# Attention and mixture-of-experts block: keys and queries projected by one matmul each and laid out through a DRAM image

## The chip, the cores and the metric

The kernel runs on one NeuronCore of one Trainium2 chip. The metric is the device time of one execution in microseconds, and the median of the runs counts. One microsecond is written us.

## What is computed

The reference is one transformer block over 32 batches of 256 tokens with 128 features. Cut to what matters here:

```python
h = layernorm(x) * (1 + ca) + sa                      # modulated, per batch
q = (h @ Wq.T + bq).reshape(b, 16, 256, 8)            # a plain reshape of [256, 128] to 16 heads x 256 x 8
k = (h @ Wk.T + bk).reshape(b, 16, 256, 8)            # so head n holds tokens 16n .. 16n+15, 16 positions per token
v = (h @ Wv.T + bv).reshape(b, 16, 256, 8)
scores = where(mask, q @ k.T, 0) * 8 ** -0.5          # band of +-128 positions; outside it the score is 0, not -inf
out = softmax(scores) @ v
x = x + ga * out
h = layernorm(x) * (1 + cb) + sb
x = x + gb * moe(h)                                   # 8 experts, top 2, hidden 512, gelu
```

The reshape matters: position i of a head is token i // 16 and the block of eight features i % 16. Keys and queries thus have to be rearranged from "feature by token" to "eight features by position".

## The kernel before

It is written in engine blocks: one instruction stream each for SyncE (SP, which issues most DMAs), GpSimd (POOL), VectorE (DVE), ScalarE (ACT) and TensorE (PE). Each stream waits on semaphores by hand.

**Stages.** A setup stage, the attention stage, a stage of 72 expert steps (`expert_step`), and a closing stage that adds the two expert outputs. Only setup and attention are touched.

**Tiling of attention.** A chunk is two batches (512 tokens), and there are 16 chunks. A group is four heads of one batch, so a chunk has 8 groups and there are 128. Each engine's stream runs a function `slot(it, g)` for every group: the first 16 groups (`BODY`, two chunks) are unrolled, the next 96 are a loop of six iterations of 16 slots, then 16 and 15 more unrolled. Inside a slot, `s` is the slot's number within the chunk (0 to 7), `j` its number within the batch (0 to 3), `T` the chunk and `B` the batch. The pipeline is: scores of group G, then in slot G+1 the shift of queries, in slot G+2 shifted scores and exponentials, in slot G+3 the product with values, in slot G+4 the turning back.

**One slot.** PE computes the four heads' scores with the mask (L1365, L1368) into two alternating PSUM banks. DVE takes row maxima from them (`maxima`, L979) and then writes the negated maxima, the shift minimum, into `nshift` (L1040). PE in the next slot adds these to the queries (L1413, L1416), ACT copies the result (L1212), PE computes the shifted scores (L1377), ACT exponentiates (L1207), POOL clears two triangles of the probabilities (L640, L642), and PE multiplies with the values (L1398, `weigh_values`). POOL also copies the shift into `e_arg` (L632) once a slot. A batch's other work (residual, second layer norm, routing) is spread over the slots `j` on POOL, DVE and ACT, and POOL issues two row scatters in slots `j` = 1 and 2 (L656).

**The layout of keys and queries.** `k_pack` and `q_pack` hold, for each head of the group (32 partitions), 8 rows of the leading part, 8 rows of the other part and 8 rows again, so that float32r matmuls of one pass keep float32's precision; the 25th row (`SHIFT`) carries the shift, or ones for keys. `k_diag` is `k_pack` with each head's rows on a block of its own; four DMAs write it (`spread_k`, L472).

**Preparation of chunk T+1, during chunk T.** Slot 0: `tokens` (transposes, L1312), `modulate` (ACT, L1167), `values` (L1319 on PE, L783 on DVE). Then eight rounds of `project` (L1330 and L1335): keys in slots 1 to 4 (`KEY_SLOTS`), queries in slots 2, 3, 5 and 6 (`QUERY_SLOTS`). A round is a bf16 matmul for the bias and 16 float32 matmuls of 32 output rows and 128 columns, one for each of four feature blocks and four heads. ACT rounds its PSUM bank to float32r (`round_piece`, L1173) and DVE subtracts or keeps it and writes the result into its final place with a stride (`pack`, L799). The layer-norm statistics of chunk T+2 are made in slots 4 to 6 (`layer_*`). SP stores the values in slot 1, loads them back by head in slot 4 (L464) and issues `spread_k` in slot 5.

Of the kernel before, what the change touches and what calls it, by code (L numbers as in the profile page):

```python
# [5 lines left out]
P = 128  # L6
F32 = mybir.dt.float32
# [12 lines left out]
HG = 4  # L20
# [9 lines left out]
CQ = C // 4  # L30
# [89 lines left out]
def build(nc, x, wq, bq, wk, bk, wv, bv, w_gate, w1, b1, w2, b2, cond, wmod, out):  # L120
    with ExitStack() as ctx:
# [18 lines left out]
        x_mid = dram("x_mid", [NB, S, E])  # L140

# [20 lines left out]
        low_mask = sb("low_mask", [P, 2])  # L162
        quad = sb("quad", [P, 1])
        bias_ind = sb("bias_ind", [P, 4, P], BF16)


        w_slot = sb("w_slot", [P, 2, C, SLOT])
        wvT = sb("wvT", [P, E])
        experts = sb("experts", [P, NE, EXP])
        bias_lhs = sb("bias_lhs", [P, 2, CQ, P], BF16)  # L170
# [14 lines left out]
        rounded = sb("rounded", [P, 2, 4, P], F32R)  # L185
# [34 lines left out]
        x_new = sb("x_new", [P, 2, NBLK, E])  # L220
# [24 lines left out]
        expert_idi = sb("expert_idi", [P, NE], I32)  # L245
# [10 lines left out]
        pad_idi = sb("pad_idi", [P, NBLK], I32)  # L256
# [3 lines left out]
        step_idi = sb("step_idi", [P, STEPS], I32)  # L260
# [45 lines left out]
        s_bias = sem("s_bias")  # L306
# [10 lines left out]
        s_rq = sem("s_rq")  # L317
        s_rk = sem("s_rk")
# [83 lines left out]
        NLD = 6  # L402
# [26 lines left out]
        def _(sp):  # L429
            for n, w in enumerate((wk, wq, wv)):  # L430
                sp.dma_start(w_nat[:, n, :], w).then_inc(s_ld, 16)
            sp.dma_start(bv_all[:, :], bv.rearrange("(o e) -> o e", o=1).to_broadcast([P, E])).then_inc(s_ld, 16)
# [11 lines left out]
            for n, b in enumerate((bk, bq)):  # L444
                for a in range(3):
                    sp.dma_start(bias_row[4 * a:4 * a + 4, n, :, :],
                                 b.rearrange("(q c d) -> c q d", c=4, d=D)).then_inc(s_bias, 16)
# [1121 lines left out]
```

## Time and profile before

| | us |
|---|---|
| median of 3 runs | 1290.58 |
| the runs | 1287.94 to 1296.56 |
| the profiled execution's own time | 1292.85 |
| its span, first to last instruction | 1291.1 |
| attention stage, first score to last product of group 127 | about 61 to 912 |
| expert steps | about 960 to 1240 |

Share of the span busy: PE 88%, PE weight loads 69%, DVE 71%, ACT 55%, POOL 52%. Mean granted TensorE clock 0.957 of full speed. A profile row gives the busy time of a kind of instruction, the mean of one in ns, and the idle time of the engine before it with what ended it. Matmul durations overlap one another, so the length of a piece of PE work is read from the start of one instruction to the start of the next.

### The profile page before, as it was taken

The page shows a single profiled execution, that of the slowest core. Times are in us where ns is not written, and L with a number is a line of the kernel's source. Part 1 is how long each engine was busy: PE and PEld are TensorE (multiplying, and loading weights), DVE is VectorE, ACT ScalarE, POOL GpSimd, SP SyncE. Part 2 cuts the span into 40 slices and gives each one's busy share as a digit, 9 for nine tenths or more (in the row PEclk, how much of TensorE's full clock was granted, in tenths as well). Part 3 has the DMA queues.
Part 4 walks back from the last instruction along what each step waited for, and adds up shares of the span by engine and source line. Part 5 has one row for each costly group of instructions (what it writes and reads, how often), then busy time and mean ns, then how long its engine had stood idle before and what let it go on. Part 6 is the DMA issues. An engine that isn't in the chain of part 4 may idle for free. (4 is left out here: it accounts for less than half of the span.)

```text
span 1291.1 us, 38758 instructions
## 1 busy us (share of the span) xinstructions
PE 1134.5 (88%) x12098; PEld 888.0 (69%) x12098; DVE 914.1 (71%) x3054; ACT 714.3 (55%) x1779; POOL 673.3 (52%) x1015
## 2 busy tenths in 40 slices
PE   1599999989979989997997999999349999999977
PEld 0477777766767767776775777767238888888852
DVE  6677888968869886886987889878354555554525
ACT  1256766656656665665665666666324555555520
POOL 7013455546545564664555555566734555555530
PEclk9799999989989998998998999999769999999989
DMA  1337432313324132241423234221153222222238
GB/s 38 53 63 197 80 63 78 70 42 65 60 55 89 47 67 48 65 84 44 73 48 61 52 86 70 41 59 46 34 174 101 66 72 68 66 71 63 67 108 307
DMA packets 239652, 98.12 MB, mean 76 GB/s; under 512 B 142240, under 2 KB 227816, under 8 KB 239496
## 3 DMA queue, kind: packets, MB, share of 16 engines
q1 hardware_dynamic: 228488, 73.86, 27.2%
q0 software_dynamic: 8704, 17.97, 4.0%
q10 hardware_dynamic: 2304, 4.20, 0.8%
q8 instruction: 99, 1.62, 0.5%
q14 instruction: 57, 0.47, 0.1%
HBM read 47.50 MB, written 31.70 MB: 61 GB/s over the span
## 5 line engine op out<-in xcount | busy, mean ns | idle before, releaser
L640 POOL TENSOR_SCALAR_AFFINE_SELECT probs<-probs 128x512 f32<-128x512 f32 x128 | 81.5, 637 | 313.6 <-ACT probs L1207 313.6
L718 POOL DMA_INDIRECT y_token<-y_out,dest x144 | 157.5, 1093 | 140.4 <-issue 79.0
L979 DVE TENSOR_REDUCE row_max<-pS1b 128x2 f32<-128x512 f32 x256 | 174.4, 681 | 58.7 <-PE pS1b L1368 56.4
L979 DVE TENSOR_REDUCE row_max<-pS1a 128x2 f32<-128x512 f32 x256 | 175.3, 685 | 48.2 <-PE pS1a L1368 44.8
L1207 ACT ACTIVATE probs<-pS2b 128x512 f32<-128x512 f32 x256 | 154.2, 602 | 81.8 <-PE pS2b L1377 81.5
L1365 PE MATMUL pS1a<-k_diag,q_pack 128*128 128x256 f32 x512 | 129.6, 333 | 40.4 <-issue 27.6
L1207 ACT ACTIVATE probs<-pS2a 128x512 f32<-128x512 f32 x256 | 154.4, 603 | 2.6 <-PE pS2a L1377 1.8
L1530 PEld LDWEIGHTS pO<-w_ring,hidT 128*128 128x128 f32 x1152 | 135.8, 192 | 20.0 <-issue 19.2
L656 POOL DMA_INDIRECT x_expert<-h_rows,row_i x128 | 130.1, 1017 | 34.8 <-issue 34.5
L1530 PE MATMUL pO<-w_ring,hidT 128*128 128x128 f32 x1152 | 145.0, 279 | 2.7 <-DVE y_sum L1141 2.1
L1398 PE MATMUL pO<-probs,v_slot 128*32 128x256 f32 x2048 | 136.9, 385 | 0.0
L1377 PE MATMUL pS2b<-q_shift,k_diag 128*128 128x256 f32 x512 | 125.4, 326 | 1.0 <-ACT probs L1207 0.8
L1365 PEld LDWEIGHTS pS1a<-k_diag,q_pack 128*128 128x128 f32 x512 | 79.1, 195 | 67.8 <-issue 38.0
L1377 PE MATMUL pS2a<-q_shift,k_diag 128*128 128x256 f32 x512 | 122.4, 321 | 0.0
L1281 ACT ACTIVATE y_out<-y_sum,row_gate 128x128 f32<-128x128 f32 x144 | 50.0, 394 | 124.8 <-DVE y_sum L1141 124.8
L1365 PE MATMUL pS1b<-k_diag,q_pack 128*128 128x256 f32 x512 | 117.0, 310 | 1.3 <-DVE row_max L979 1.3
L1212 ACT ACTIVATE q_shift<-pB 128x256 fp32r<-128x256 f32 x128 | 49.2, 385 | 120.1 <-PE pB L1416 118.8
L1365 PEld LDWEIGHTS pS1b<-k_diag,q_pack 128*128 128x128 f32 x512 | 79.3, 192 | 42.2 <-issue 36.7
L1108 DVE COPY w_ring<-experts 128x1156 f32 x72 | 55.3, 768 | 51.0 <-PE pO L1530 42.7
L1377 PEld LDWEIGHTS pS2b<-q_shift,k_diag 128*128 128x128 f32 x512 | 80.2, 197 | 1.8 <-ACT probs L1207 1.8
L642 POOL TENSOR_SCALAR_AFFINE_SELECT probs<-probs 128x512 f32<-128x512 f32 x128 | 81.4, 636 | 0.0
L1398 PEld LDWEIGHTS pO<-probs,v_slot 128*32 128x32 f32 x2048 | 56.0, 109 | 36.5 <-issue 2.9
(235 smaller groups left out, 2644.4 us busy)
## 6 DMA issues: line engine op xcount, KB each, us to landing
k_diag<-k_pack SPq DMA_DIRECT2D x64, 256.0 KB
xs<-x_expert SPq DMA_DIRECT2D x72, 130.0 KB, 2.3
fin_y<-y_token SPq DMA_DIRECT2D x16, 512.0 KB, 5.9
x_in<-in_L_attn_x_dram SPq DMA_DIRECT2D x16, 256.0 KB, 3.3
v_rows<-xn SPq DMA_DIRECT2D x16, 256.0 KB, 2.3
v_slot<-v_rows SPq DMA_DIRECT2D x32, 128.0 KB, 6.6
x_res<-in_L_attn_x_dram SPq DMA_DIRECT2D x32, 128.0 KB
experts<-in_L_ffn_W_dram SPq DMA_DIRECT2D x16, 256.0 KB, 4.7
```

What stands on the lines that cost most here:

```text
L640: pool.affine_select(out=pr[:, :, P:2 * P], in_=pr[:, :, P:2 * P], compare_op=ALU.is_ge, fill=0.0, base=0, pattern=[[0, HG], [-1, P]], cha ...
L642: pool.affine_select(out=pr[:, :, 2 * P:3 * P], in_=pr[:, :, 2 * P:3 * P], compare_op=ALU.is_ge, fill=0.0, base=-1, pattern=[[0, HG], [1, P]],
L656: pool.indirect_dma_start(x_expert[:, :], bass.IndirectOffsetOnAxis(ap=row_i[:, b, k, e:e + 1], axis=0), h2_rows[:, b, e, k, :], None).the ...
L718: pool.indirect_dma_start(y_token[:, :], bass.IndirectOffsetOnAxis(ap=dest[:, (u - 1) % SU, k:k + 1], axis=0), y_out[:, (u - 1) % 2, k, :] ...
L979: dve.tensor_reduce(row_max[:, g % 2, h, :], pS1[h % 2][:, :].rearrange("p (k j) -> p k j", k=NBLK), AX_X, ALU.max).then_inc(s_red, 1)
L1108: dve.tensor_copy(w_ring[:, r, :], experts[:, bass.ds(e, 1), :].rearrange("p o n -> p (o n)")).then_inc(s_w, 1)
L1207: act.activation(probs[:, g % 2, h, :], pS2[h % 2][:, :], ACT.Exp).then_inc(s_exp, 1)
L1281: act.activation(y_out[:, q, k, :], y_sum[:, q, k, :], ACT.Copy, scale=row_gate[:, (u - 1) % SU, k:k + 1]).then_inc(s_yout, 1)
L1365: pe.matmul(pS1[h % 2][:, k * S:(k + 1) * S], q_pack[:, par, s, k * P:(k + 1) * P], k_diag[:, par, s, h, :], start=(k == 0), stop=False, s ...
L1377: last = pe.matmul(pS2[h % 2][:, k * S:(k + 1) * S], k_diag[:, g2 // CG, g2 % CG, h, k * P:(k + 1) * P], q_shift[:, g % 2, :], start=True, ...
L1398: last = pe.matmul(pO[SLOT * h:SLOT * h + SLOT, 0:S], v_slot[:, g3 // CG, k, g3 % CG, h, :], probs[:, (g - 3) % 2, h, k * S:(k + 1) * S], ...
L1530: last = pe.matmul(pO[:, k * E:(k + 1) * E], hidT[:, q, c, k * P:(k + 1) * P], w, start=(c == 0), stop=(c == HC - 1))
```

## The change

- **Projection.** `project` is one float32 matmul of 128 output rows and 512 columns for keys and one for queries. `w_dc` has its columns in the order (feature of the block, block). The bias is no longer a matmul: it is added per partition by ACT and DVE.
- **Two parts.** ACT writes `high` (rounded, with bias), DVE writes `low` = PSUM + bias - `high`. `low` shares its memory with `hT`, and `high` is one buffer for keys and queries.
- **DRAM image.** SP writes three parts (high, high, low or high, low, high) of 256 KB each into an image in DRAM, whose rows are the 128 rows of the packed layout (`write_image`). It then reads the image, 1 MB, into `stage` (`read_image`). Constant rows of the images are written once in setup, 1 MB each. POOL copies `stage` into `k_pack` or `q_pack` in four pieces of two groups, 128x512 each, reading with a stride of 512 bytes (`unpack`).
- **Timing.** Preparation is two chunks ahead: loads in slot 0, statistics in slots 1 to 3, tokens, modulation and values in slot 4, both projections in slot 5, `high` of keys in slot 5, `low` in 6, write of keys in 7, `high` of queries in 7, `low` in slot 0 of the next chunk with the read of keys and the write of queries, unpack of keys in slots 2 and 3, read of queries and `spread_k` in slot 4, unpack of queries in 5 and 6. Chunk 1 has a schedule of its own inside chunk 0 (`first`).
- **Shift minimum.** The copy into `e_arg` goes from POOL, once a slot, to DVE, once a batch. `nshift` has four buffers for it.
- **Memory.** `x_new` is `x_res`, which is loaded one batch later; several setup tensors move.

```diff
+            def project(u, n):
+                if n == 0:
+                    pe.wait_ge(s_hT, CB * (u + 1))
+                else:
+                    pe.wait_ge(s_v, u + 1)
+                pe.matmul(pP[n][:, :].rearrange("p (h g r) -> p h g r", h=HG, r=R), w_dc[:, n, :],
+                          hT[:, :].rearrange("p (g h r) -> p h g r", h=HG, r=R), start=True, stop=True).then_inc(s_pB if n else s_pA, 1)
...
+            def round_high(u, n):
+                act.wait_ge(s_pB if n else s_pA, 2 * u + 2)
+                if n == 1:
+                    act.wait_ge(s_img[0], 16 + 16 * PARTS * (u + 1))
+                    act.wait_ge(s_lo[0], u + 1)
...
+                act.activation(high[:, :, :, :].rearrange("p h g r -> p (h g r)"), pP[n][:, :], ACT.Identity,
+                               bias=bias_dc[:, n:n + 1]).then_inc(s_hi[n], 1)
...
+            def write_image(u, n):
+                apart(sp, s_hi[n], u + 1)
+                apart(sp, s_lo[n], u + 1)
+                apart(sp, s_img[n], 16 + 16 * PARTS * u)
+                apart(sp, s_stage[n], 16 * u)
+                for part in range(PARTS):
+                    piece = low if part == 1 + n else high
+                    sp.dma_start(images[n].rearrange("(h s) i -> h (s i)", h=HG)[:, part * D * S * CG:(part + 1) * D * S * CG]
+                                 .rearrange("h (p i) -> p h i", p=P),
+                                 piece[:, :, :, :].bitcast(F32).rearrange("p h g r -> p h (g r)")).then_inc(s_img[n], 16)
+
+            def read_image(u, n):
+                apart(sp, s_img[n], 16 + 16 * PARTS * (u + 1))
+                if n == 1:
+                    apart(sp, s_k, PIECES * (u + 1))
+                else:
+                    apart(sp, s_q, PIECES * u)
+                sp.dma_start(stage[:, :, :, :].bitcast(F32).rearrange("p c g r -> p (c g r)"), images[n]).then_inc(s_stage[n], 16)
...
+            def unpack(u, n, i, par):
+                apart(pool, s_stage[n], 16 * (u + 1))
...
+                dst = k_pack if n == 0 else q_pack[:, par, :, :]
+                pool.tensor_copy(dst[:, GP * i:GP * i + GP, :].rearrange("p g (r c) -> p g r c", r=R),
+                                 stage[:, :, GP * i:GP * i + GP, :].rearrange("p c g r -> p g r c")).then_inc(s_q if n else s_k, 1)
...
+            def remainder(u, n):
+                dve.wait_ge(s_hi[n], u + 1)
+                if n == 0:
+                    dve.wait_ge(s_pB, 2 * u + 2)
+                else:
+                    dve.wait_ge(s_img[0], 16 + 16 * PARTS * (u + 1))
+                dve.scalar_tensor_tensor(out=low.rearrange("p h g r -> p (h g r)"), in0=pP[n][:, :],
+                                         scalar=bias_dc[:, n:n + 1],
+                                         in1=high[:, :, :, :].bitcast(F32).rearrange("p h g r -> p (h g r)"),
+                                         op0=ALU.add, op1=ALU.subtract).then_inc(s_lo[n], 1)
...
 # SP, slot
+                if ahead and s == 5:
+                    store_v(T + 2)
+                if ahead and s == 7:
+                    write_image(T + 2, 0)
+                if soon and s == 0:
+                    read_image(T + 1, 0)
+                    write_image(T + 1, 1)
+                if soon and s == 4:
                     load_v(T + 1, 1 - par)
+                    read_image(T + 1, 1)
                     spread_k(T + 1, 1 - par)
...
 # POOL, slot, behind the two affine_select
+                if soon and s in (2, 3, 5, 6):
+                    for i in range(PIECES // 2):
+                        unpack(T + 1, s // 4, PIECES // 2 * (s in (3, 6)) + i, 1 - par)
+                if first and s in (5, 7):
+                    for i in range(PIECES):
+                        unpack(1, s // 6, i, 1)
...
 # DVE, slot, behind maxima(1)
+                if ahead and s == 6:
+                    remainder(T + 2, 0)
+                if soon and s == 0:
+                    remainder(T + 1, 1)
+                if j == 0 and live(B - 1, NB):
+                    dve.wait_ge(s_nm, GB * B)
+                    after(dve, s_f1, NBLK * (B - 2))
+                    dve.tensor_scalar(e_arg[:, (g // GB - 1) % 2, :].rearrange("p (g h k) -> p g k h", h=HG, k=NBLK),
+                                      nshift[:, :, :, :, SHIFT].bitcast(F32), 0.0, None, ALU.min).then_inc(s_earg, 1)
```

The eight `round_piece` of ACT, the eight `pack` of DVE and the eight rounds of `project` of each chunk go.

## Rows read from the trace of the kernel before

**Rows 1.** The page, part 1: busy us, share of the span, instructions.

```profile
PE 1134.5 (88%) x12098; PEld 888.0 (69%) x12098; DVE 914.1 (71%) x3054; ACT 714.3 (55%) x1779; POOL 673.3 (52%) x1015
```

**Rows 2.** Timeline of PE, L1413, once a slot: start us, us, what.

```profile
713.75 0.36 PE L1413 MATMUL pB<-q_pack,ident_r 128*128 128x256 f32 x1
765.68 0.36 PE L1413 MATMUL pB<-q_pack,ident_r 128*128 128x256 f32 x1
817.25 0.36 PE L1413 MATMUL pB<-q_pack,ident_r 128*128 128x256 f32 x1
862.85 0.39 PE L1413 MATMUL pB<-q_pack,ident_r 128*128 128x256 f32 x1 [0.41 <-DVE nshift L1040]
904.97 0.39 PE L1413 MATMUL pB<-q_pack,ident_r 128*128 128x256 f32 x1 [0.47 <-DVE nshift L1040]
```

**Rows 3.** Windows: stretch, us, PE, PEld, DVE, ACT, POOL busy, clock, DMA share, GB/s.

```profile
862.85:883.79 20.94, 19.48 (x180) 14.82 (x180) 16.99 (x60) 13.03 (x33) 13.71 (x24) 1.00 0.12 36
883.79:904.97 21.18, 19.07 (x177) 14.46 (x177) 16.93 (x60) 14.09 (x37) 16.06 (x28) 1.00 0.12 36
713.75:765.68 51.93, 49.69 (x637) 38.15 (x636) 44.38 (x149) 34.61 (x84) 30.74 (x53) 1.00 0.33 65
```

**Rows 4.** Timeline of PE, one round of projection and what follows it.

```profile
767.98 0.39 PE L1330 MATMUL pPa<-bias_ind,bias_lhs 128*128 128x512 bf16 x1
769.31 0.51 PE L1365 MATMUL pS1b<-k_diag,q_pack 128*128 128x256 f32 x2
```

**Rows 5.** Chain of waits in the closing stage: start us, us, what.

```profile
1284.86 1.73 PE pS1b L1540 x4
```

**Rows 6.** Waits in 862.85:904.97: who, for whom, us in total, times, longest.

```profile
PE pB L1413 <- DVE nshift L1040: 3.8, 7, 1.1
DVE row_max L979 <- PE pS1b L1368: 2.5, 4, 0.8
DVE logits L831 <- PE pO L1435: 1.6, 2, 0.9
DVE stats L807 <- POOL x_new L705: 1.5, 2, 1.0
DVE row_max L979 <- PE pS1a L1368: 1.2, 4, 0.4
```

**Rows 7.** Groups of instructions by form: count, busy us, mean ns, idle before.

```profile
L799 DVE SCALAR_TENSOR_TENSOR k_pack<-rounded,low_mask,pPa 128x512 fp32r<-128x512 f32 x64 | 71.9, 1123 | 3.6 <-ACT rounded L1173 3.1
L783 DVE TENSOR_TENSOR xn<-pPb,bv_all 128x512 f32<-128x512 f32 x16 | 11.1, 691 | 3.2 <-PE pPb L1319 2.8
L752 DVE BATCH_NORM_STATS2 stats<-x_in 128x6 f32<-128x128 f32 x64 | 13.6, 275 | 0.0
L102 DVE SCALAR_TENSOR_TENSOR r_tmp<-r_tmp,half_var 128x4 f32<-128x4 f32 x48 | 8.2, 171 | 1.7
L640 POOL TENSOR_SCALAR_AFFINE_SELECT probs<-probs 128x512 f32<-128x512 f32 x128 | 81.5, 637 | 313.6 <-ACT probs L1207 313.6
L701 POOL TENSOR_TENSOR h2f<-h2f,ga_all 128x256 f32<-128x256 f32 x32 | 23.4, 732 | 5.7 <-POOL h2f L696 3.4
L632 POOL TENSOR_SCALAR e_arg<-nshift 128x8 f32<-128x8 f32 x128 | 32.3, 252 | 49.9 <-DVE nshift L1040 46.8 <-issue 1.4
```

**Rows 8.** DMA queue of SP in 713.75:765.68: packets, MB, share of 16 engines.

```profile
q1 hardware_dynamic: 12032, 2.75, 29.4%
```

**Rows 9.** DMA issues of the whole run: KB each, us to landing.

```profile
v_rows<-xn SPq DMA_DIRECT2D x16, 256.0 KB, 2.3
fin_y<-y_token SPq DMA_DIRECT2D x16, 512.0 KB, 5.9
```

**Rows 10.** Timeline of the setup: start us, us, what, idle before.

```profile
7.93 12.48 DVE L742 TENSOR_SCALAR c_exp<-c_exp 128x128 f32<-128x128 f32 x1 [7.81 <-ACT c_exp L1161]
40.45 3.78 SPq L464 DMA_DIRECT2D v_slot<-v_rows  x2
60.93 0.76 PE L1365 MATMUL pS1a<-k_diag,q_pack 128*128 128x256 f32 x2 [7.78 <-DMA k_diag<-k_pack]
```

More of the change, by code:

```diff
@@ L29 @@
 C = S // R
-CQ = C // 4
 BODY = 2 * CG
@@ L443, in _ @@
             load_x_at(1, 1)
[L444 to L447, printed above, removed]
+            for n in range(2):
+                sp.wait_ge(s_const, n + 1)
+                sp.dma_start(images[1 - n], (q_pack[:, 0, :, :], stage[:, :, :, :])[n].bitcast(F32)).then_inc(s_img[1 - n], 16)
             sp.dma_start(b1_rows[:, :], b1.rearrange("x (c p) -> (x c) p", p=P)).then_inc(s_late, 16)
@@ L498, in slot @@
                 par = (g // CG) % 2
-                if s == 2 and live(T + 2, CHUNKS):
+                first = isinstance(it, int) and it == 0 and g < CG
+                ahead = live(T + 2, CHUNKS)
+                soon = live(T + 1, CHUNKS) and live(T, CHUNKS) and not first
+                if ahead and s == 0:
                     load_x_at(T + 2, par)
@@ L932, in _ @@
-            step(dve.tensor_copy(bias_part[:, 2, :, :, :], bias_rest[:, :, :, :]))
-            step(dve.tensor_scalar(bias_mine[:, 0, :, :, :], bias_part[:, 0, :, :, :], part_row[0:12, 0:1], None, ALU.mult))
-            for part in range(1, 3):
-                step(dve.scalar_tensor_tensor(out=bias_mine[:, part, :, :, :], in0=bias_part[:, part, :, :, :],
-                                              scalar=part_row[0:12, part:part + 1], in1=bias_mine[:, part - 1, :, :, :],
-                                              op0=ALU.mult, op1=ALU.add))
@@ L974, in slot @@
                 par = (g // CG) % 2
-                prep = live(T + 1, CHUNKS) and live(T, CHUNKS)
+                first = isinstance(it, int) and it == 0 and g < CG
+                ahead = live(T + 2, CHUNKS)
+                soon = live(T + 1, CHUNKS) and live(T, CHUNKS) and not first
                 def maxima(h):
@@ L1194, in slot @@
                 par = (g // CG) % 2
+                first = isinstance(it, int) and it == 0 and g < CG
+                ahead = live(T + 2, CHUNKS)
+                soon = live(T + 1, CHUNKS) and live(T, CHUNKS) and not first
                 B, j = GB * it + g // GB, g % GB
                 b = (g // GB) % 2
-                prep = live(T + 1, CHUNKS) and live(T, CHUNKS)
                 batch = GB * it + (g - 4) // GB
@@ L1356, in slot @@
                 par = (g // CG) % 2
-                prep = live(T + 1, CHUNKS) and live(T, CHUNKS)
+                first = isinstance(it, int) and it == 0 and g < CG
+                ahead = live(T + 2, CHUNKS)
+                soon = live(T + 1, CHUNKS) and live(T, CHUNKS) and not first
                 def scores(h):
@@ L1483, in slot @@
                     shifted_scores(3)
-                if prep and s == 0:
-                    values(T + 1)
-                if prep and s in QUERY_SLOTS:
-                    project(T + 1, 1, QUERY_SLOTS.index(s))
-                if s not in QUERY_SLOTS and s != 0:
+                if first and s == 0:
+                    values(1)
+                if first and s == 1:
+                    project(1, 1)
+                if ahead and s == 4:
+                    values(T + 2)
+                if ahead and s == 5:
+                    project(T + 2, 1)
+                if s not in (4, 5):
                     weigh_values()
```

280 lines of the change are left out of this document (131 added, 149 removed).

## The prediction

> **What bounds the kernel now.** I read the page first, for the shares: PE is busy 88% of the span and nothing else above 71% [rows 1]. That is an average over four stages, so I went to the timeline of PE and took the matmul that comes once a slot. From 713.75 to 765.68 a full chunk takes 51.93 us [rows 2]. In that window PE is busy 49.7 us, DVE 44.4, ACT 34.6, POOL 30.7, at full clock [rows 3]. So the attention stage is bound by PE, with DVE not far below: whatever leaves PE pays until DVE or a chain of waits takes over. The last chunk shows where that is. It prepares nothing, and its eight slots from 862.85 to 904.97 take 42.12 us, 5.3 a slot [rows 2, 3]. In it PE waits 3.8 us for the shift minimum, which DVE writes behind the fourth maximum [rows 6].
>
> **PE.** A round of projection costs the stretch from its bias matmul to the next score, 767.98 to 769.31: 1.33 us [rows 4]. Eight rounds are 10.6 us a chunk, and they go. What comes is two matmuls of 512 float32 columns. The closing stage has such ones: two of them in 1.73 us, 0.87 each [rows 5]. So 10.6 - 1.7 = 8.9 us of PE a chunk are freed, and PE alone would make the chunk 51.93 - 8.9 = 43.0 us. From the other side: the last chunk's 42.12 less its 3.8 of waits is 38.3, plus 1.7 for projection and about 1.4 for tokens and values (an estimate: values are again 512 columns, 0.87, and four transposes are shorter) is 41.4 us of PE without any wait.
>
> **DVE.** The last chunk tells how long DVE is occupied by a batch. Its waits there are 2.5 + 1.2 + 1.6 + 1.5 = 6.8 us [rows 6]; (42.12 - 6.8) / 2 = 17.7 us a batch. The change removes eight `pack` of 1.12 us and adds two `remainder`. The nearest row for one is the addition of 128x512 from PSUM, 0.69 us, the farthest `pack`'s 1.12, whose price is the strided write that `remainder` does not have [rows 7]. I take 0.7. The copy into `e_arg` adds 0.2 a batch. What matters is where the rest falls. The statistics of chunk T+2 now lie in slots 1 to 3: four of 0.27 [rows 7], four short ones, and a guess with three Newton rounds, 12 dependent instructions of 0.17 that follow each other at 0.2, so about 4 us, most of it in slot 2, which already has the routing of a batch. First half of the chunk: 17.7 + 0.7 + 0.2 + 3.9 = 22.5 us of DVE against 19.2 of PE. Second half: 17.7 + 0.7 (values) + 0.7 + 0.2 = 19.3 of DVE against 19.2 + 3.1 = 22.3 of PE. Two PSUM banks of scores let neither engine run a half chunk ahead, so the halves add: 22.5 + (22.3 + about 1.5 of the waits for the shift that the last chunk shows) = 46.3 us. The saving is 5.6 us a chunk, not 8.9: DVE takes 3.3 of it back.
>
> **ACT.** Eight copies go and two come, on an engine busy 34.6 of 51.9 [rows 3]. Worth nothing by itself; it is covered by PE. But ACT gets a wait: `high` of queries in slot 7 waits until the image of keys has landed, with the fourth exponential and the next slot's queries queued behind it.
>
> **POOL.** The 30.7 busy us of a chunk [rows 3] lose eight `e_arg` of 0.25 and gain eight `unpack` of 128x512. The trace has no such copy. From below: the triangle clearing of 128x512, one input, 0.64 us. From above: a two-input operation, 0.73 for 256 elements, so 1.46 for 512 [rows 7]. It is one-input, but with a stride; `pack` on DVE costs 1.12 / 0.69 = 1.6 times its unstrided neighbour. 0.64 x 1.6 = 1.0 us is what I take. POOL then has 30.7 - 2.0 + 8.0 = 36.7 busy us of 46.3 (40.4 at the upper price). In slots 2 and 3 it runs two or three us late, since slot 3 also has the batch's four large operations. The product with values that needs POOL's triangles comes at the end of the following slot, some 3 us of slack, so I book zero; without that cover it would be 2 us a chunk.
> The Trainium skill speaks against this copy (GPSIMD Engine Reference, Performance pitfalls for Q7 kernels): reads of SBUF with a step above 8 bytes cost about 2.9 instead of 1.9 cycles an element, which at 1.2 GHz makes 1.24 us. No row of before has the case; by that price POOL would be busy 38.6 us, still under the chunk, and the sum the same.
>
> **DMA.** SP's queue now moves 2.75 MB a chunk in 29.4% of 51.93 us, so 15.3 us at 180 GB/s [rows 8]. The images add three writes of 256 KB and one read of 1 MB, twice: 3.67 MB, 20 us at that rate. The 16 engines then work 35 of 46 us: no bound, but transfers will lengthen one another. A write of 256 KB lands in 2.3 us, so three take between 2.3 and 6.9; 512 KB lands in 5.9, so 1 MB takes 5.9 to 11.8 [rows 9]. I take 5.5 and 7. The tightest place is slot 6 to 7: `low` of keys is ready 0.45 into slot 6, ACT wants the keys' image landed about 0.65 into slot 7, 1.2 slots or 7 us later. It holds by about 1 us, so zero. Read of keys in slot 0, unpack from the end of slot 2: covered. Read of queries is issued behind the 3.8 us in which SP issues the values' load [rows 10] and behind POOL's unpack of keys, near 4.5; wanted at 6.2: covered at 7 us. SP's other waits are moved past nothing that PE needs within a slot. One batch later for `x_res` is harmless: it is needed three slots on.
>
> **Setup.** First score is now at 60.93, 7.8 us after PE ran out of work [rows 10]. Projection of chunk 0 gets shorter by the rounds, but then the trip is serial: values' load issued to about 45 (it ends at 44.2 now [rows 10]), write of keys landed 50, read landed 57, unpack 61, read of queries, since `stage` is one buffer, landed 68, first score 69. DVE also does a 128x2048 constant while POOL clears memory, and a DVE instruction on SBUF was held 12.48 us in that stretch [rows 10], so 2 to 3 us of shift are in those times. +8 us; between +4 and +12.
>
> **The sum**, against the profiled execution's 1292.85 (the median is 2.3 below): setup +8; chunk 0, with rounds gone but two preparations, -3; chunk 1, beside the expert weights' loads, -3; chunks 2 to 13, 12 x 5.6 = -67; chunk 14 goes from 6.5 a slot (817.25 to 862.85, seven slots [rows 2]) near the last one's 5.3, -7; chunk 15 and everything behind it, 0. Total -72: 1221, and 1219 on the median's basis. I say 1220.
>
> **Rivals.**
> - *Forecast*, half chunk by DVE, half by PE: 1220, own range 1205 to 1237. Chance 0.50.
> - *DVE does not bind*: statistics fit in its waits of slots 0 and 1. For it: DVE still waits up to 0.8 us at a time there [rows 6] and the extra `remainder` fills only part. Then 44.5 a chunk, 13 x 1.8 less: 1197. Chance 0.13.
> - *POOL is the bound*: unpack at 1.46 or more and slots 2 and 3 late by 4 us, so the product with values waits. For it: the stride; against: 5 us idle left. 48.8 a chunk: 13 x 2.5 more, 1253. Chance 0.15.
> - *ACT waits for the keys' image*: writes at their upper bound with other transfers between, 3 us each chunk. 1220 + 13 x 3 = 1259. Chance 0.12.
> - *Slower than before*: the read of queries lands late. It is issued together with the values' 32-byte pieces and the 1 MB of `k_diag`. If it takes the upper 11.8 us plus 5 for what shares the engines, it lands at 7.4 instead of 6.2, POOL stands in front of it with the next triangles and scatters behind, and 6.7 us a chunk pass to PE: 53.0 a chunk, 1220 + 13 x 6.7 = 1307. It decides from 5.6 us a chunk. For it: 35 of 46 us of DMA; against: POOL has slack there. Chance 0.10.
>
> **Numbers.** The range is 1197 to 1260: it leaves out the slower case and the edges. A change under 1% (13 us) is about what a measurement of this kernel cannot tell from none. Faster 0.86: the first four cases, less some for POOL and ACT together; within 1% 0.05; slower 0.09.
>
> **What would show it.** The once-a-slot matmul: a full chunk 46.3 us apart (44.5 or 48.8 in the rivals). PE's projection rows 0.87 each. DVE: waits of PE for `nshift` concentrated in slots 2 and 3, `remainder` near 0.7. POOL: `unpack` near 1.0, and whether L1398's place waits for the triangles. ACT: no wait in front of `high` of queries; a wait for an image there means the fourth case. POOL waiting for `stage` before unpacking queries means the last. First score near 69. The forecast is wrong if DVE is occupied under 17 us a batch or if any image lands later than its slot.

## The result, and the profile after

| | before | after |
|---|---|---|
| median us, four runs each | 1289.54 | 1388.03 |
| the runs | 1287.94 to 1296.56 | 1384.47 to 1396.31 |
| span of the profiled execution | 1291.1 | 1386.6 |
| mean granted TensorE clock | 0.957 | 0.882 |

The ratio is 1.076, 95% interval 1.070 to 1.081: the change makes the kernel 7.6% slower, and the prediction of 1220 us missed by 168. One of the six executions of e7 below, 1314.29 us, fell in a slower state of the chip and is left out of e7's figures. The page, part 1, of the kernel after (it answers to [rows 1]):

```profile
PE 1075.3 (78%) x7939; PEld 849.5 (61%) x7939; DVE 903.1 (65%) x2961; ACT 673.8 (49%) x1683; POOL 768.7 (55%) x1015
```

4,159 matmuls went, but PE's busy time fell by only 59 us and its share by ten points; no engine has more than PE's 78%. So something waits. The timeline of PE, the once-a-slot matmul (L1413 before, L1459 now; [rows 2]), at three chunk borders:

```profile
497.64 0.39 PE L1459 MATMUL pB<-q_pack,ident_r 128*128 128x256 f32 x1
562.61 0.39 PE L1459 MATMUL pB<-q_pack,ident_r 128*128 128x256 f32 x1
617.70 0.39 PE L1459 MATMUL pB<-q_pack,ident_r 128*128 128x256 f32 x1
```

The chunk from 562.61 takes 55.1 us, the one before it, at whose end the loop jumps back, 65.0. Before, these were 51.9 and 59.2. Over chunks 2 to 13 the mean chunk is (917.4 - 198.3) / 12 = 59.9 us against (817.25 - 162.84) / 12 = 54.5. Up to the last such matmul (904.97 before, 1001.85 now) the loss of 96.9 us splits into: setup 16.4 (the first such matmul at 83.47, was 67.1), chunk 0 19.7, chunk 1 -0.6, chunks 2 to 13 64.7, chunks 14 and 15 -3.2. The loop jumps back behind chunks 3, 5, 7, 9 and 11; the other chunks of the loop are called straight here. Of the 64.7 us, 50 come from 4.2 us in each of the twelve chunks, and 15 from the five back edges, each of which adds 9.3 us to its chunk instead of 6.4.

The windows of five slots of one chunk, and the sum of its eight (columns as in [rows 3]; slots 2, 3, 4, 6 and 7 in this order). A window runs from the once-a-slot matmul of its slot to that of the next slot, so PE's wait for `nshift` ahead of slot 3 stands at the end of window 2:

```profile
567.56:576.86 9.30, 5.14 (x47) 3.85 (x46) 8.56 (x37) 3.56 (x10) 6.76 (x8) 1.00 0.13 28
576.86:583.44 6.58, 6.58 (x50) 5.41 (x50) 6.08 (x29) 3.69 (x9) 1.66 (x3) 0.74 0.13 28
583.44:590.40 6.96, 5.72 (x55) 4.61 (x54) 5.27 (x10) 6.12 (x15) 6.13 (x11) 1.00 0.76 80
...
596.51:606.20 9.69, 5.14 (x49) 3.83 (x47) 8.63 (x23) 3.52 (x10) 9.04 (x11) 0.90 0.88 222
606.20:613.33 7.13, 7.13 (x50) 6.07 (x51) 4.74 (x22) 4.00 (x9) 1.77 (x3) 0.65 0.54 168
...
sum 55.09, PE 45.02 PEld 34.87 DVE 45.01 ACT 31.98 POOL 35.70; mean PE 5.63 PEld 4.36 DVE 5.63 ACT 4.00 POOL 4.46
```

Read it in two steps. In slots 2 and 6 PE works 5.1 us of 9.3 and 9.7 while DVE is busy nearly throughout: DVE sets their length. In slots 3 and 7, right behind, PE is busy all the time but at a clock of 0.74 and 0.65. And DVE's sum, 45.0, is higher than the 44.4 of before [rows 3], though eight `pack` of 1.1 us left it. The waits of PE in this chunk:

```profile
PE pB L1459 <- DVE nshift L1082: 8.2, 2, 4.5
PE pB L1504 <- ACT q_shift L1262: 1.2, 1, 1.2
PE pS1b L1411 <- DVE row_max L1012: 0.5, 1, 0.5
```

What DVE does in slot 6 ahead of `nshift`, from the timelines of DVE (first three) and POOL:

```profile
601.27 0.15 DVE L90 TENSOR_SCALAR half_var<-mean_var 128x2 f32<-128x2 f32 x1
601.46 0.67 DVE L92 TENSOR_SCALAR rstd<-half_var 128x2 int32<-128x2 int32 x1
602.17 3.17 DVE L94 TENSOR_SCALAR rstd<-rstd 128x2 int32<-128x2 int32 x1
...
602.12 0.65 POOL L694 TENSOR_SCALAR_AFFINE_SELECT probs<-probs 128x512 f32<-128x512 f32 x1
602.71 0.64 POOL L696 TENSOR_SCALAR_AFFINE_SELECT probs<-probs 128x512 f32<-128x512 f32 x1
603.29 2.01 POOL L676 CAST q_pack<-stage 128x512 fp32r<-128x512 f32 x2
```

Two elements a partition take DVE 3.17 us instead of 0.17, and it is free again at 605.3, when POOL's two triangles and two copies, back to back, are over. The fourth maximum and `nshift` stand behind it in DVE's queue, and PE waits for them. In slot 2 the two copies follow each other just as closely, yet there each hold ends with the one copy that is running, at 574.6 and 575.6:

```profile
573.66 0.96 DVE L94 TENSOR_SCALAR rstd<-rstd 128x2 int32<-128x2 int32 x1
574.72 0.90 DVE L103 SCALAR_TENSOR_TENSOR r_tmp<-r_tmp,half_var 128x4 f32<-128x4 f32 x1
...
573.56 2.03 POOL L676 CAST k_pack<-stage 128x512 fp32r<-128x512 f32 x2
```

So a hold can last as long as POOL's whole chain, but does not always. What decides between the two, no run settles. The same groups by form over the chunk, and the prices of the new operations:

```profile
L94 DVE TENSOR_SCALAR rstd<-rstd 128x2 int32<-128x2 int32 x2 | 4.1, 2065 | 0.1
L92 DVE TENSOR_SCALAR rstd<-half_var 128x2 int32<-128x2 int32 x2 | 1.2, 578 | 0.1
L861 DVE SCALAR_TENSOR_TENSOR hT<-pPa,bias_dc,high 128x512 fp32r<-128x512 f32 x1 | 0.7, 740 | 0.0
L676 POOL CAST q_pack<-stage 128x512 fp32r<-128x512 f32 x4 | 4.1, 1058 | 0.0
```

The prices of `remainder` and of the copy are those that were predicted; the held instructions are what was not. The Trainium skill has the rule (SBUF — State Buffer, Who interferes with whom): copies, casts and `tensor_scalar` of VectorE can take a port pair that it shares with GpSimd, and whoever comes second blocks for the other's whole instruction. The trace agrees in kind: `TENSOR_SCALAR` and casts are held (L92, L94, and L941 with up to 0.87 us instead of 0.16), while maxima read from PSUM never are (0.62 to 0.69 us in all steady chunks). In length it agrees in slot 2 only: in slot 6 the hold outlasted the instruction that was running by three more, and there the measurement decides. Two other kinds were held as well, L103 for 0.90 us and L954, a `TENSOR_TENSOR`, for 1.07, instead of 0.16 and 0.15.

### The profile page after: what moved, and what is told of

It is laid out like the page before. It is cut to its first block, busy times and chain, and to the rows that moved or that the text cites. A ratio compares the mean times of both kernels' runs of the same rounds, so it can differ in the third digit from the quotient of the medians.

```text
span 1386.6 us, 30484 instructions
## 1 busy us (share of the span) xinstructions
PE 1075.3 (78%) x7939; PEld 849.5 (61%) x7939; DVE 903.1 (65%) x2961; ACT 673.8 (49%) x1683; POOL 768.7 (55%) x1015
## 4 chain that ended last, share of the span: by engine, by line
PE 39%; issue 20%; DVE 17%; DMA 9%; POOL 8%; ACT 4%; DVEq 1%; SPq 1%; POOLq 1%; ACTq 0%
DMA y_token<-y_out,dest 6%; PE pO L1444 5%; DVE row_max L1012 4%; PE pS2a L1423 4%; PE pS1b L1411 4%; PE pS2b L1423 4%; PE pS1a L1411 3%; PE pB L1459 2%; PE pB L1504 2%; PE pO L1584 2%; PE pS1b L1414 2%; PE pB L1517 2%; PE pS1a L1414 1%; DMA fin_y<-y_token 1%; DVE stage L803 1%
## 5 line engine op out<-in xcount | busy, mean ns | idle before, releaser
L694 POOL TENSOR_SCALAR_AFFINE_SELECT probs<-probs 128x512 f32<-128x512 f32 x128 | 81.3, 635 | 322.3 <-ACT probs L1257 321.7
L1411 PE MATMUL pS1a<-k_diag,q_pack 128*128 128x256 f32 x512 | 142.8, 364 | 68.8 <-DMA k_diag<-k_pack 32.4
L1257 ACT ACTIVATE probs<-pS2b 128x512 f32<-128x512 f32 x256 | 154.1, 602 | 58.3 <-PE pS2b L1423 54.9
L1257 ACT ACTIVATE probs<-pS2a 128x512 f32<-128x512 f32 x256 | 153.3, 599 | 18.8 <-PE pS2a L1423 15.9
L1459 PE MATMUL pB<-q_pack,ident_r 128*128 128x256 f32 x128 | 53.9, 421 | 124.7 <-DVE nshift L1082 114.3
L1584 PEld LDWEIGHTS pO<-w_ring,hidT 128*128 128x128 f32 x1152 | 137.6, 193 | 19.7 <-issue 18.2
L1423 PE MATMUL pS2b<-q_shift,k_diag 128*128 128x256 f32 x512 | 138.9, 356 | 2.9 <-ACT probs L1257 1.2
L1423 PE MATMUL pS2a<-q_shift,k_diag 128*128 128x256 f32 x512 | 137.3, 354 | 0.0
L1411 PE MATMUL pS1b<-k_diag,q_pack 128*128 128x256 f32 x512 | 127.1, 334 | 6.1 <-DVE row_max L1012 5.7
L1459 PEld LDWEIGHTS pB<-q_pack,ident_r 128*128 128x128 f32 x128 | 27.6, 216 | 136.2 <-DVE nshift L1082 123.0
L1411 PEld LDWEIGHTS pS1b<-k_diag,q_pack 128*128 128x128 f32 x512 | 92.8, 222 | 26.4 <-DVE row_max L1012 13.7
L1423 PEld LDWEIGHTS pS2b<-q_shift,k_diag 128*128 128x128 f32 x512 | 90.8, 221 | 6.4 <-ACT probs L1257 6.0
L1423 PEld LDWEIGHTS pS2a<-q_shift,k_diag 128*128 128x128 f32 x512 | 93.9, 228 | 0.6 <-issue 0.4
```

What stands on the lines that cost most here:

```text
L694: pool.affine_select(out=pr[:, :, P:2 * P], in_=pr[:, :, P:2 * P], compare_op=ALU.is_ge, fill=0.0, base=0, pattern=[[0, HG], [-1, P]], cha ...
L1257: act.activation(probs[:, g % 2, h, :], pS2[h % 2][:, :], ACT.Exp).then_inc(s_exp, 1)
L1411: pe.matmul(pS1[h % 2][:, k * S:(k + 1) * S], q_pack[:, par, s, k * P:(k + 1) * P], k_diag[:, par, s, h, :], start=(k == 0), stop=False, s ...
L1423: last = pe.matmul(pS2[h % 2][:, k * S:(k + 1) * S], k_diag[:, g2 // CG, g2 % CG, h, k * P:(k + 1) * P], q_shift[:, g % 2, :], start=True, ...
L1459: pe.matmul(pB[:, 0:S], ident_r[:, :], q_pack[:, g1 // CG, g1 % CG, :], start=True, stop=False, skip_group_check=True)
L1584: last = pe.matmul(pO[:, k * E:(k + 1) * E], hidT[:, q, c, k * P:(k + 1) * P], w, start=(c == 0), stop=(c == HC - 1))
```

## Experiments

Columns of the table: median us; interval of the ratio to before; then, from the starts of the once-a-slot matmul, the mean of chunks 2 to 13, chunk 8 (straight) and chunk 9 (with the loop's back edge at its end).

| kernel | us | ratio | mean | chunk 8 | chunk 9 |
|---|---|---|---|---|---|
| before | 1290 | 1 | 54.5 | 51.9 | 58.3 |
| after | 1388.0 | 1.070 to 1.081 | 59.9 | 55.1 | 66.1 |
| e1_unpack_act | 1352.8 | 1.047 to 1.052 | 57.4 | 52.9 | 63.2 |
| e2_unpack_sixteenth | 1304.0 | 1.009 to 1.016 | 54.0 | 50.1 | 58.8 |
| e3_before_copies | 1304.0 | 1.010 to 1.015 | 55.7 | 53.0 | 59.5 |
| e4_guess_late | 1370.2 | 1.060 to 1.066 | 58.7 | 55.9 | 63.7 |
| e5_keys_slot2 | 1305.6 | 1.011 to 1.015 | 53.5 | 50.3 | 59.7 |
| e6_fillers | 1346.9 | 1.041 to 1.047 | 56.7 | 55.5 | 61.2 |
| e7_best | 1302.3 | 1.005 to 1.012 | 53.8 | 48.9 | 60.2 |
| e8_start | 1380.9 | 1.069 to 1.074 | 59.9 | 55.2 | 65.9 |
| e9_more_fillers | 1329.0 | 1.026 to 1.033 | 55.3 | 53.5 | 57.1 |
| e10_balanced | 1275.9 | 0.983 to 0.993 | 51.8 | 46.4 | 61.4 |
| e11_balanced_fill | 1256.2 | 0.969 to 0.977 | 49.7 | 48.4 | 51.2 |
| e12_gaps | 1351.0 | 1.045 to 1.054 | 57.1 | 52.8 | 63.3 |
| e13_first_chunk | 1383.9 | 1.064 to 1.075 | 59.8 | 55.3 | 66.3 |
| e14_minimum_pool | 1374.5 | 1.063 to 1.066 | 59.3 | 55.5 | 64.4 |

**Is it GpSimd's copies?** e2 cuts them short, e1 moves them to ScalarE:

```diff
-  pool.tensor_copy(dst[...], stage[...])            # e2: [:, :, 0:1, :] of both from chunk 2 on
+  act.activation(dst[...], stage[...], ACT.Copy)    # e1, at the end of ACT's slots 2, 3, 5, 6
```

> The kernel after, in which GpSimd copies only a sixteenth of each piece from the third chunk on (what is left out: the other fifteen sixteenths of queries and keys, so the output is not the reference's). Nothing moves to another engine and every transfer stays. Theory A: a copy falls from 1.02 us to below 0.3, the hold shortens to that of the triangles, a chunk falls from 60.6 to 45 to 49 us, total 1230 to 1290. Theory B and theory C: nothing that they blame is touched, total 1370 to 1390.

> The kernel after, with the copy of the image out of stage (8 pieces of 1.02 us per chunk) on ScalarE at the end of its slots instead of on GpSimd. Theory A (VectorE's small instructions are held while GpSimd works back to back on triangles and copies, so nshift comes late in slots 2 and 6): the wait of TensorE for nshift (8.2 us per chunk) and the clock lost behind it go, a chunk falls from 60.6 us on average to 46 to 49, the total to 1230 to 1290. Theory B (the images come late over the DMA queue): the transfers are the same, so the total stays within 1% of 1388. Theory C (VectorE simply has too much to do in slot 2, with the layer statistics): VectorE's list is unchanged, so at most 2 us per chunk are won, total above 1355. ScalarE gets 8.2 us per chunk more and may cost a few us per chunk in slot 4.

e2 won 84 of the 98 us with every transfer in place, so late images are not the cause. Its windows of slots 2, 3 and 4 and the sum:

```profile
528.41:536.28 7.87, 5.13 (x46) 3.84 (x45) 7.13 (x37) 3.56 (x10) 5.13 (x9) 1.00 0.12 34
536.28:543.16 6.88, 6.53 (x50) 5.29 (x51) 5.70 (x29) 3.42 (x8) 1.50 (x2) 0.75 0.14 27
543.16:550.28 7.12, 5.70 (x56) 4.58 (x55) 3.53 (x10) 6.28 (x16) 4.64 (x12) 1.00 0.79 99
...
sum 50.07, PE 43.31 PEld 32.83 DVE 39.24 ACT 31.79 POOL 29.56; mean PE 5.41 PEld 4.10 DVE 4.90 ACT 3.97 POOL 3.70
```

DVE's busy time fell from 45.0 to 39.2 us without any instruction less: 5.8 us a chunk had been holding, 4.3 of them at the batch's guess alone (L92 and L94 on two elements). But the total stopped at 1304, above what was expected, with three things left in the chunk: DVE really is full in slot 2 (7.13 of 7.87), the clock falls in slot 3, and ScalarE is full in slot 4 (6.28 of 7.12; the layer's normalising stands ahead of `q_shift`). So the theory of DVE's load in slot 2 was partly right. Against before, e2's steady chunks are not slower (54.0 in the mean, before 54.5); it ends 14 us behind because setup and chunk 0 still take 14.2 and 18.6 us more. e1 won only 35 us, because its copies in slot 3 made exactly this ScalarE list longer, as its window of slot 4 shows:

```profile
561.54:572.92 11.38, 8.23 (x54) 6.17 (x54) 3.94 (x10) 8.14 (x17) 4.11 (x9) 0.70 0.87 157
```

**ScalarE's list.** e5 is e1 with all four copies of the keys in slot 2.

```diff
-  if soon and s in (2, 3, 5, 6): ...
+  if soon and s == 2: all four copies of the keys
+  if soon and s in (5, 6): two of the queries each
```

> The copies on ScalarE as in e1_unpack_act, but the four of the keys all in slot 2, none in slot 3, where ScalarE already has the layer's and the batch's normalising and TensorE waited for its q_shift. If ScalarE's list in slot 3 is what gives e1's slot 4 its 10.6 to 11.4 us (7.1 in the kernel after), slot 4 falls back to about 7.1, a chunk by 3.5 to 4 us, the total from 1353 to about 1300 to 1310. If the keys' image lands too late for four copies in slot 2, ScalarE stalls there instead, slot 2 or 3 grows and the total stays near 1350.

As expected, slot 4 is back at 7.1 us and the total at 1306; slot 3 rose from 6.1 to 7.7, at a clock of 0.59.

**Hold by load, or by the chain?** e12 keeps all of GpSimd's work but makes each triangle and copy wait until the one before it has ended; e3 puts copies that nobody needs into the kernel before; e4 moves two groups of small DVE instructions behind `nshift`.

```diff
+  apart(pool, s_aff, 2 * (G - 2) + 1)    # e12: between the triangles; the same ahead of the copies and between them
```

> The kernel after with the same copies and triangles on GpSimd, but each waits for the one before it to have ended (a gap between them instead of back to back). If a small instruction of VectorE is held until a whole back-to-back chain of GpSimd is over, it now gets in at the first gap: no hold over 1.1 us, VectorE's busy time in a straight chunk falls from 45.0 towards 40 to 42 us, the waits for nshift (3.7 and 4.5 us) fall to 1 to 2, total 1310 to 1345. If the hold goes by GpSimd's busy time however it is cut, VectorE stays at 44 to 45 us and the total at 1380 to 1395.

> The kernel before, with four copies of 128x256 (f32 to f32r, into a buffer that nobody reads any more, about 2 us together) on GpSimd behind the triangles in slots 2, 3, 5 and 6 from the third chunk on; nothing waits for them. Theory A: VectorE's small instructions are held in those slots and TensorE waits for nshift, so the kernel before slows by 2 to 6 us per chunk, total 1320 to 1380. Theories B and C: the added work is off every path, total 1289 within 1%. The batch's long stretch on GpSimd leaves it with some 10 us of idle time per chunk, so that its own load alone should cost nothing.

> The kernel after, with two groups of small dependent instructions of VectorE (the batch's first guess of the root in slots 2 and 6, the layer's first Newton step in slot 2) moved from before nshift to behind it; GpSimd keeps its copies. Theory A: they are held just the same but nobody waits for them there; most of the 8.2 us per chunk of waiting for nshift and the clock behind it go, total 1300 to 1340. Theory C (plain load) expects less, 1 us per moved microsecond of work: 3 us per chunk, total near 1345. Theory B: total unchanged at 1388.

e12, the windows of slot 6 and of the chunk:

```profile
581.44:587.84 6.40, 5.15 (x47) 3.83 (x46) 5.34 (x23) 3.52 (x10) 5.36 (x7) 1.00 0.89 221
...
sum 52.79, PE 43.60 PEld 32.76 DVE 42.01 ACT 32.06 POOL 36.65; mean PE 5.45 PEld 4.10 DVE 5.25 ACT 4.01 POOL 4.58
```

POOL is busy 36.7 us, more than after, yet DVE falls to 42.0 and slot 6 from 9.7 to 6.4 us; the guess's step on two elements is 0.17 again, and no small DVE instruction takes more than 1.1. So it is not the amount of POOL's work that makes the long hold, but how it lies in time. That DVE gets in at the gaps is not shown: in slot 6 the guess's step ran at 586.69, one microsecond ahead of the triangles, and slot 2 of the kernel after lets DVE in between two copies without a gap. Slot 2, with DVE's own load and holds of up to a microsecond, stays at 8.9; the wait for `nshift` there is 3.3 us where 1 to 2 were expected, and the total, 1351, is 6 above the expected range. e3 lost 14.5 us (1.1 in a straight chunk, DVE 44.4 to 45.5 with the same instructions), so holds slow the kernel before too, but by less than the 2 to 6 us a chunk expected, and the total is only 2 us above the 1% that the other theories allowed. Its copies were busy 1.6 us a slot with gaps between them, not 2.0 without. e4 won 18 us where 50 to 90 were expected. The waits of PE in it:

```profile
PE pS1a L1409 <- DVE row_max L1012: 4.8, 2, 3.0
PE pB L1457 <- DVE nshift L1078: 2.6, 3, 1.5
```

The hold only moved: from before `nshift` to before the next slot's first maximum. That nobody waits for DVE there was my error: windows 2 and 3 together take 16.3 us (15.9 in the kernel after), 6 and 7 16.3 (16.8), with DVE busy 14.1 and 13.0 of them.

**The clock.** e6 and e9 give PE 12 and 30 matmuls that nobody reads, ahead of the wait for `nshift` in slots 3 and 7 of the kernel after.

```diff
+  if soon and ahead and s in (3, 7):
+      for i in range(FILL):    # 12 in e6, 30 in e9
+          pe.matmul(pP[0][:, 0:S], ident_r, q_pack[:, par, s, :], start=True, stop=True)
   pe.wait_ge(s_nm, G)
```

> The kernel after, with 12 matmuls of 128x256 that nobody reads on TensorE between the first scores and the wait for nshift in slots 3 and 7 of the steady chunks. The wait for nshift there is 3.7 and 4.5 us; the fillers take about 2.6 us of it. If the fall of the granted clock behind the wait (0.74 and 0.65 of full) is what makes slots 3 and 7 long, it stays nearer to 1.00, slots 3 and 7 lose 1 to 2 us each, and the total falls to 1345 to 1370 though TensorE does more work. If those slots are long for another reason (their own waits), the fillers win nothing: 1385 to 1400.

> As e6_fillers, with 30 matmuls instead of 12 in slots 3 and 7. The 12 took 1.44 us of a wait of 3.7 to 4.5 us (TensorE was still idle 1.6 and 3.1 us) and the granted clock still fell (0.74 and 0.62); its gain of 41 us came at the loop's back edges alone, straight chunks stayed at 54.5 to 55.5 us. Theory clock: 30 fillers fill the wait nearly to its end, the clock stays near 1.00, slots 3 and 7 fall from 6.6 and 7.5 to about 5.5 each, a straight chunk to 52 to 53, total 1320 to 1335. Theory that those slots are bound by something else: straight chunks stay at 54.5 or more, total 1345 or more.

Slots 3 and 7 in e6, then in e9:

```profile
550.59:557.17 6.58, 6.58 (x50) 5.36 (x51) 5.61 (x29) 3.43 (x8) 1.50 (x2) 0.74 0.11 24
580.10:587.59 7.49, 7.49 (x51) 6.39 (x51) 4.75 (x22) 4.00 (x9) 1.78 (x3) 0.62 0.48 158
```

```profile
546.66:552.76 6.10, 5.60 (x50) 4.11 (x50) 5.60 (x29) 3.58 (x9) 1.67 (x3) 1.00 0.18 31
575.61:581.02 5.41, 5.32 (x50) 4.13 (x51) 4.77 (x23) 4.03 (x10) 2.02 (x4) 1.00 0.67 221
```

In e6 PE still idled about 3 us in slots 2 and 6 (busy 6.6 of 9.4 and of 9.7), and the clock still fell; straight chunks won nothing. In e9 PE was busy 8.7 of 9.4 and of 9.8 us in slots 2 and 6, the clock stayed at 1.00, and slots 3 and 7 are 0.5 and 1.7 us shorter than after, with more work for PE. So the clock's part in these two slots is 2.2 us, and 1.6 of it reach the straight chunk (53.5 against 55.1). Both also shortened the chunks at the back edge, by 5 to 9 us. There PE waits for "issue" (nothing that the profile shows), 2.8 to 3.3 us and again about 2 at each of the five back edges of the kernel after. In e6 three of the five showed no such wait, in e9 each showed one of 3.0 to 3.4. Why extra matmuls change that is not settled.

**The start.** e8 writes the constant of `stage` with ScalarE, puts the write of keys ahead of the load of `v_slot` and begins the experts' loads a slot later; e13 moves only the queue's order in chunk 0.

> The kernel after with its start and first chunk alone changed: the constant of stage written by ScalarE instead of VectorE (where it was held for 19.5 us), the keys' image written ahead of the load of v_slot, and the experts' loads begun one slot later and behind the images in the queue. If the 16.4 us of the setup and the 19.7 us of chunk 0 come from these, the once-a-slot matmul first runs at 71 to 76 instead of 83.5 and chunk 0 falls from 64.8 to 50 to 58: total 1360 to 1372. If chunk 0's stall comes from elsewhere (the chain keys written, read, copied, queries read, copied), chunk 0 stays at 62 or more: total 1375 to 1385. The chunks from the third on stay at 55.1 and 65 us.

> The kernel after, in whose first chunk SyncE's queue issues the write of the third chunk's keys' image ahead of the spreading of the second chunk's keys (4 transfers, about 4 us of issue) and of the experts' loads, which begin a slot later. In the kernel after this write is issued at 130.7 us, ScalarE waits for it 13.5 us and TensorE 15.9 us in slot 7 of chunk 0 (20.9 us long). If the queue's order is the cause, the write leaves 6 to 8 us earlier, slot 7 falls to 13 to 15 and chunk 0 from 64.8 to 57 to 60: total 1375 to 1384. If the cause is the chain itself (GpSimd's copy of the keys ends at 121.8 and only then may the queries be read), slot 7 stays above 18 and chunk 0 above 62.

Two rows of the kernel after say what they aim at, DVE's constant and the first score (timelines), and two of SP's issues in chunk 0:

```profile
3.62 19.53 DVE L803 TENSOR_SCALAR stage<-q_pack,shift_row 128x2048 fp32r<-128x2048 f32 x1 [1.95 <-POOL q_pack L623]
76.19 0.77 PE L1411 MATMUL pS1a<-k_diag,q_pack 128*128 128x256 f32 x2 [32.45 <-DMA k_diag<-k_pack]
...
121.90 0.34 SPq L485 DMA_DIRECT2D stage<-images  x1
130.70 0.38 SPq L475 DMA_DIRECT2D images<-high  x1
```

e8: ScalarE wrote the constant in 2.00 us, but the next DVE copy was then held 14.5 us in the same stretch; the first score came at 69.84, 6.3 us earlier. Chunk 0 stayed at 62.9, and chunk 1, beside the experts' loads that now fall there, grew by 5.8: in all 7 us. That is the second case of the expectation: the two rows were not what held chunk 0. e13: the write left at 120.45 instead of 130.70, slot 7 fell from 20.9 to 15.3 and chunk 0 from 64.8 to 58.3, about as expected. Then PE waited for what had been put behind:

```profile
PE pS1a L1412 <- DMA k_diag<-k_pack: 10.2, 1, 10.2
```

Chunk 1 gave 3.7 us back, and of the total only 4 us are gone, with overlapping intervals. The rest of chunk 0 is the chain itself, two images through one `stage`; that was not taken apart further.

**The minimum.** e14 undoes the move of the shift minimum to DVE alone.

> The kernel after with one part undone: the minimum of the shift against zero is on GpSimd again, one instruction of about 0.25 us at the start of each slot, instead of one of about 0.45 us per batch on VectorE. VectorE gains 0.9 us per chunk in slots 0 and 4, where it is not the bound (4.4 and 5.2 us busy of 5.0 and 7.1); GpSimd's back-to-back chain grows by 0.25 us a slot. Theory of the hold: no gain, 0 to 0.5 us per chunk lost, total 1385 to 1396. If moving the minimum to VectorE was itself a cause of the loss, the total falls below 1380.

It won 13.5 us, where none was expected (intervals 1.063 to 1.066 and 1.070 to 1.081 do not overlap). Of the 12.9 us between the two profiled executions, 7.4 lie in chunks 2 to 13, 0.6 a chunk, and 5.2 behind the last once-a-slot matmul, where neither kernel is changed and where the stretch varies from 379 to 387 us among the runs here. So about 7 us, half of the gain, can be put down to the minimum. DVE's busy time in chunk 8 fell from 45.0 to 42.7, more than the two instructions' own 0.5, and slot 6 from 9.7 to 9.2: the guess is ahead of the triangles now, and the long hold is on `nshift` itself, over one triangle and two copies instead of two and two:

```profile
598.41 2.59 DVE L1087 SCALAR_TENSOR_TENSOR nshift<-row_max,nfloor 128x8 fp32r<-128x8 f32 x1
```

**A version that beats both.** e7 combines e5, e8, DVE's layer statistics spread over slots 1 to 3, and half of ScalarE's normalising drawn forward in slot 3; e10 also spreads ScalarE's copies; e11 adds 8 unread matmuls in slots 2, 3 and 7.

```diff
+  if soon and s == 1: unpack(T + 1, 0, 0, 1 - par)           # ACT, end of slot; e10
+  if soon and s == 2: one copy mid-slot, two at the end      # e10
+  if ahead and s == 3: three of four normalising instructions mid-slot, one at the end
```

> A version meant to beat both: copies on ScalarE (keys in slot 2, queries in slots 5 and 6), the start of e8_start, the layer's statistics on VectorE spread over slots 1 to 3 instead of packed into slot 2, and half of ScalarE's normalising drawn forward within slot 3. Sum from the runs so far: e1's 1353, less 4 us per chunk for slot 4 (13 chunks, 52), less about 1 to 2 us per chunk for slot 2 and the clock behind it (20), less 15 to 20 for the start and chunk 0: 1255 to 1275, below the 1289 of the kernel before. If VectorE's load in slot 2 was not what bound it, 1275 to 1295.

> e7_best with ScalarE's list spread: one copy of the keys at the end of slot 1, one in the middle and two at the end of slot 2 (four at the end of slot 2 made q_shift late in slot 3, which took 8.4 to 9.6 us), and three of the four normalising instructions in the middle of slot 3. Slot 3 falls to 6.0 to 6.5, slot 4 to 6.1: a straight chunk 46 to 47 us instead of 48.9, total 1270 to 1285. If the keys' image has not landed at the end of slot 1, slot 2 grows by 1 to 3 us and the total stays near 1300.

> e10_balanced with 8 matmuls that nobody reads ahead of the wait for nshift in slots 2, 3 and 7. If they cut the back edge as in e6_fillers (there some 4 to 6 us per pair of chunks) the total falls by another 20 to 35 us, to 1240 to 1265; if e6's gain depended on the long wait for nshift, which these kernels do not have, it is 1270 to 1290.

e7 missed its range: slot 2 fell to 6.6 us, but four copies at its end (4.0 us of ScalarE) made `q_shift` late, and slot 3 rose to 8.5 at a clock of 0.80. e10 mended that and is 1.2% faster than before. In chunks 7, 9 and 13 of it slot 6 took 10.3 to 10.8 us instead of 6.6, as ScalarE waited 3 us for the queries' image: in a faster kernel the transfers begin to be late. e11 is 2.7% faster than before, at 1256 us. Its unread matmuls make chunk 8 longer, 48.4 us against 46.4 in e10; the gain is at the back edges, where none of the five shows a wait for "issue" and chunk 9 takes 51.2 us instead of 61.4. Its page, part 1, and the sum of chunk 8:

```profile
PE 1054.5 (84%) x8251; PEld 826.5 (66%) x8251; DVE 820.5 (65%) x2960; ACT 791.6 (63%) x1812; POOL 638.3 (51%) x887
```

```profile
sum 48.44, PE 45.25 PEld 34.73 DVE 38.95 ACT 39.30 POOL 27.07; mean PE 5.66 PEld 4.34 DVE 4.87 ACT 4.91 POOL 3.38
```

## Why the prediction was wrong, step by step

- **PE.** Right. One projection, two passes, is busy 1.0 us with its end, so the two take at most 2.0 where 1.74 was taken, and PE is busy 43.3 us in a straight chunk of e2 and 42.6 in one of e10, against the 43.0 of the prediction.
- **DVE.** The step that failed first. `remainder` costs 0.74, where 0.7 was taken. But the small dependent instructions were priced as if POOL were idle: the 17.7 us of a batch come from a chunk in which POOL makes no copies, and the layer's 12 were put at 0.2 each. In the kernel after, POOL's copies hold DVE for 5.8 us a chunk (e2): 4.3 at the batch's guess, 0.7 at the layer's steps, the rest in routing and `nshift`. One row that shows it, the 12.48 us of L742 [rows 10], was in my hands, and I used it for the setup alone. The steady chunks had another, the guess at twice its price already in the kernel before (0.17 us when not held):

```profile
L93 DVE TENSOR_SCALAR rstd<-rstd 128x2 int32<-128x2 int32 x32 | 10.4, 325 | 1.1
```

What it cost in length: slots 4 to 7 (583.44 to 613.33), said to take 23.8 us by PE, took 29.9; the other four, said to take 22.5 by DVE, took 55.1 - 29.9 = 25.2. The slot with the layer's statistics and the one without (2 and 6) stall alike, so the load I blamed was not the main one.
- **POOL.** Price right, 1.06 us a copy where 1.0 was taken. The estimate of 1.24 us from the 2.9 cycles an element of the Trainium skill (GPSIMD Engine Reference, Performance pitfalls for Q7 kernels) is above what this copy shows. "So I book zero" was wrong: I asked who waits for POOL's results (nobody for long) and not whom POOL's work holds up while it runs. The rival that made POOL the bound looked at its lateness, too.
- **ACT.** No wait for the keys' image in the steady chunks, as said. What was missed is slot 4: normalising ahead of `q_shift`, 1.2 to 1.4 us of wait for PE.
- **Clock.** All terms were at full clock, as in [rows 3]. A wait of 3.7 or 4.5 us brought its own fall of the clock to 0.74 and 0.65 behind it, 1.6 to 2.2 us a straight chunk (e9).
- **Back edge.** Not in the sum, which took the straight chunk and its saving for all twelve. Each of the five back edges costs 2.9 us more than before, 15 us in all; why is open, beyond the lower clock behind it (in chunk 9 0.62 and 0.57, before 0.72).
- **DMA.** Right: a read of the image lands in 6.4 us where 7 was taken, a write in 3.2 with three overlapping where 5.5 was taken for the three. The median landings of the kernel after:

```profile
stage<-images SPq DMA_DIRECT2D x32, 1024.0 KB, 6.4
images<-high SPq DMA_DIRECT2D x64, 256.0 KB, 3.2
```

- **Setup and chunk 0.** +8 and -3 were said, +16.4 and +19.7 came. The trip of the two images is longer than summed (first score at 76.2, not 69), and SP's queue keeps chunk 2's image back behind chunk 1's spreading (e13).
- **Minimum.** Booked as 0.2 us a batch, and the instruction does take 0.24; yet undoing it won 13.5 us, of which about 7, 0.6 a chunk, lie in the attention stage (e14).
- **Rivals.** The one that ended slower than before had the sign but not the cause: from chunk 2 on neither POOL nor ACT shows a wait of 0.2 us or more for `stage` or an image. Its 53.0 us a chunk was short of 59.9 in the mean. Of the 169 us between forecast and result by chunks, 12 x (5.4 + 5.6) = 132 lie in chunks 2 to 13, 8 in the setup, 23 in chunk 0, 6 in the others.
- **What held.** With the copies off GpSimd and the lists spread, e10's straight chunk is 46.4 us, where 46.3 had been forecast, and its halves are 22.6 and 23.8 where 22.5 and 23.8 had been. That is partly luck: DVE, which was to set the first half, is busy 20.0 us of it. The sum described a kernel that this change could become, not the one it is.

## What to carry to other kernels

Before work is moved to GpSimd, look at what VectorE runs between SBUF operands in the same stretch and who waits for it: one such instruction can last as long as GpSimd's whole back-to-back chain, however small it is (3.17 us here). Search the profile of before for any instruction that takes far longer than its form, and price it wherever the two engines will meet, not only where it was seen. And price a wait of PE of several us twice: once for itself, once for the slower clock behind it.

## What was not expected of the hardware

- One DVE instruction on 128x2 elements took 3.17 us under four POOL instructions, and 0.17 us in e12, where it ran ahead of them. In slot 2 of the same chunk it was held for one copy only, 0.96 us, and DVE got in before the next.
- 30 unread matmuls a slot in two of eight slots made a kernel 59 us faster (1388 to 1329), since PE stayed at the higher of its two clocks, 2.4 GHz, in the straight chunks, and since the waits at the loop's back edge got shorter; the second part is the larger.
- The same 128x512 copy costs 1.06 us on POOL and 1.06 to 1.10 on ACT.
